# The second layer one slot later, other shares of picks, and PSUM copies with vectors innermost, in a DLRM tower kernel

### What does this kernel compute?

```python
e = jnp.stack([tbl_f[ids[:, f]] for f in range(26)], axis=1)      # 2048 x 26 x 128
sd = jnp.einsum('bfd,bd->bf', e, dense)
ss = jnp.einsum('bfd,bgd->bfg', e, e)
pairs = ss[:, iu, ju]                                             # 325 pairs, upper triangle
h = jnp.concatenate([dense, sd, pairs, dense], axis=1)            # 607 columns
h = jnp.maximum(h @ W_top1 + b_top1, 0.0)                         # 512
h = jnp.maximum(h @ W_top2 + b_top2, 0.0)                         # 256
y = h @ W_top3                                                    # 1
```

### Which lines change?

Layer one of tile t-1 runs behind the gram of slot t, layer two of tile t-2 behind gap A of slot t, and VectorE does layer three of tile t-2 behind its fold. The shares of the picks in the gaps are computed: five chunks instead of eighteen are left behind the gram, the rest goes ahead of it. Three rounds pick nine tables instead of ten and gather the tenth. The copies out of PSUM run with the vector as innermost index. In the first slots the table splits and loads come in another order, ScalarE keeps the turned pairs at the end of its slot, and held couples are kept in every slot.

```diff
@@ -40,7 +40,7 @@
 TILES_IN_ALL = 16
 ROUNDS_IN_ALL = TILES_IN_ALL // 2
-EXTRA = [4, 0, 0, 0, 0, 0, 0, 0]
+EXTRA = [4, 1, 0, 1, 0, 1, 0, 0]
 STREAM = [(r, i, c) for r in range(ROUNDS_IN_ALL) for i in range(NP - EXTRA[r]) for c in range(PARTS_OF[i])]
@@ -54,13 +54,35 @@
 IDS_BUFFERS = 2
+
 GAP_Z, GAP_A, GAP_B, GAP_C, GAP_D, GAP_E = range(6)
 GAPS = 6
-FIRST_SHARES = [16, 16, 16, 8, 0, 16]
-SHARES = [0, 6, 8, 8, 4, 18]
+AHEAD = 8
+BEHIND_FIRST_GRAM, BEHIND_GRAM = 16, 5
+ROUND_END = [sum(1 for (q, _, _) in STREAM if q <= r) for r in range(ROUNDS_IN_ALL)]
+
+
+def picks_before_gram(t):
+
+    r = t // 2
+    if r + 1 == ROUNDS_IN_ALL:
+        return len(STREAM)
+    return ROUND_END[r] + AHEAD + (t % 2) * (ROUND_END[r + 1] - ROUND_END[r]) // 2
+
+
+def shares_of(t):
+
+    behind = BEHIND_FIRST_GRAM if t == 0 else BEHIND_GRAM
+    if t == 0:
+        return [16, 16, 16, AHEAD, 0, behind]
+    n = picks_before_gram(t) - picks_before_gram(t - 1) - (BEHIND_FIRST_GRAM if t == 1 else BEHIND_GRAM)
+    n = max(n, 0)
+    return [0, n // 4, n // 4, n - n // 4 * 2 - n // 7, n // 7, behind]
+
+
 PICK_AT = [0]
 for _t in range(TILES_IN_ALL):
-    for _share in (FIRST_SHARES if _t == 0 else SHARES):
+    for _share in shares_of(_t):
         PICK_AT.append(min(PICK_AT[-1] + _share, len(STREAM)))
 GROUP = 4
@@ -103,11 +125,6 @@
         return len(UNITS)
     r, i, c = STREAM[at]
     return UNIT_AT[r, i, half_of(i, c)]
-
-
-def built_before_l3(t):
-
-    return min(units_used(t, GAP_B) + UNIT_BUFFERS, len(UNITS))
 def built_before_gram(t):
@@ -216,7 +233,7 @@
         pairs_ps = small[0:CHUNK, 0:CHUNKS * P].rearrange("p (c s) -> p c s", c=CHUNKS)
         pre2 = small[:, 0:H2]
         final_pairs = [gram[1][0:CHUNK, 0:P], gram[0][0:CHUNK, 0:(CHUNKS - 1) * P]]
-        final_pre1 = [pre1[:, 0, :], picked[0][:, 0, 0, :], picked[1][:, 0, 0, :], turned[1][:, 0, :]]
+        final_pre1 = [turned[0][:, 0, :], picked[0][:, 0, 0, :], picked[1][:, 0, 0, :], turned[1][:, 0, :]]
         idx_landed = sem("idx_landed")
         rowid_landed = sem("rowid_landed")
@@ -256,7 +273,7 @@
         def by_batch(v):
-            return v.rearrange("p (q j) v -> p v j q", j=4)
+            return v.rearrange("p (q j) v -> p j q v", j=4)
         def shifted_of(first, last):
@@ -332,16 +349,17 @@
             load_table(4)
             load_ids(2)
             load_table(5)
+            load_dense(1)
+            load_ids(3)
+            load_table(6)
             sp.dma_start(w1d2, w1_dense.rearrange("(a p) n -> p a n", a=2)).then_inc(w1d_landed, 16)
             sp.dma_start(w1p[:, :, :], w1_pairs.rearrange("(c p) n -> p c n", c=CHUNKS)).then_inc(w1p_landed, 16)
-            load_table(6)
             sp.dma_start(w2s[:, :, :], w2.rearrange("(c p) n -> p c n", p=P)).then_inc(weights_landed, 16)
             with nc.allow_non_contiguous_dma(reason="a few hundred words, once"):
                 sp.dma_start(b1s[:, :], b1.rearrange("(c p) -> p c", p=P)).then_inc(weights_landed, 16)
             sp.dma_start(b2s[:, :], on_all(b2)).then_inc(weights_landed, 16)
             sp.dma_start(w3s[:, :], on_all(w3.rearrange("n o -> (n o)"))).then_inc(weights_landed, 16)
-            load_dense(1)
-            asked = 3
+            asked = 4
             for t in range(TILES):
                 if 1 < t + 1 < TILES:
                     load_dense(t + 1)
@@ -386,7 +404,7 @@
                 if g == 0:
                     nc.scalar.copy(dense_t[t % 2][:, :], turned[n % 2][:, 0, :])
                 nc.scalar.copy(by_batch(vecs[t % 3][:, :, group[0]:group[-1] + 1]),
-                               turned[n % 2][:, 0:len(group), :].rearrange("p v (j q) -> p v j q", j=4)
+                               turned[n % 2][:, 0:len(group), :].rearrange("p v (j q) -> p j q v", j=4)
                                ).then_inc(turned_kept, 1)
             def keep_picked(n):
@@ -397,7 +415,7 @@
                 act.wait_ge(onehot_used, units_through(n))
                 low = VECS - 1 - members[-1]
                 for s in range(2):
-                    src = picked[n % 2][:, 0:len(members), s, :].rearrange("p v (j q) -> p v j q", j=4)
+                    src = picked[n % 2][:, 0:len(members), s, :].rearrange("p v (j q) -> p j q v", j=4)
                     last = nc.scalar.copy(by_batch(vecs[(2 * r + s) % 3][:, :, low:low + len(members)]), src)
                 last.then_inc(picked_kept, 1)
@@ -438,16 +456,16 @@
             def first_slot():
                 split_first(0)
                 split_first(1)
+                split_first(2)
                 act.wait_ge(zeroed, 1)
                 keep_ended(0, GAP_Z)
                 keep_turned(0, 0)
-                split_first(2)
+                split_first(3)
                 keep_turned(0, 1)
-                split_first(3)
+                split_first(4)
                 keep_ended(0, GAP_A)
-                split_first(4)
+                split_first(5)
                 keep_turned(0, 2)
-                split_first(5)
                 keep_turned(0, 3)
                 keep_ended(0, GAP_B, GAP_C)
                 for g in range(4, len(groups_of(0))):
@@ -456,17 +474,14 @@
                 keep_gram(act, nc.scalar.copy, 0, ACT_QUADRANTS, gram_kept_act)
                 keep_held(0, GAP_B, GAP_C, GAP_D)
                 pack(0)
+                keep_held(0, GAP_E)
                 split_first(6)
-                keep_held(0, GAP_E)
+                keep_pairs(0)
             def slot(t):
-                keep_pairs(t - 1)
                 keep_turned(t, 0)
                 keep_turned(t, 1)
                 keep_ended(t, GAP_A)
-                if t == 1:
-                    act.wait_ge(weights_landed, 16 * WEIGHT_DMAS)
-                relu_h1(t - 1)
                 keep_turned(t, 2)
                 keep_turned(t, 3)
                 keep_ended(t, GAP_B, GAP_C)
@@ -476,20 +491,24 @@
                     keep_turned(t, g)
                 keep_ended(t, GAP_D)
                 keep_gram(act, nc.scalar.copy, t, ACT_QUADRANTS, gram_kept_act)
-                if t % 2 == 0:
-                    keep_held(t, GAP_A, GAP_B, GAP_C, GAP_D)
+                keep_held(t, GAP_A, GAP_B, GAP_C, GAP_D)
                 if t == 1:
                     split_first(8)
-                    split_first(9)
                 pack(t)
+                if t == 1:
+                    act.wait_ge(weights_landed, 16 * WEIGHT_DMAS)
+                relu_h1(t - 1)
                 keep_ended(t, GAP_E)
                 keep_held(t, GAP_E)
+                if t == 1:
+                    split_first(9)
+                keep_pairs(t)
             def last_slot():
                 t = LAST
-                keep_pairs(t - 1)
                 keep_turned(t, 0)
                 keep_turned(t, 1)
+                keep_ended(t, GAP_A, GAP_B)
                 relu_h1(t - 1)
                 for g in range(2, len(groups_of(t))):
                     keep_turned(t, g)
@@ -588,27 +607,27 @@
             fold(0)
             for t in range(1, TILES):
-                built = built_before_gram(t - 1)
                 if t == 1:
                     dve.wait_ge(w1d_landed, 16)
                     nc.vector.tensor_tensor(w1d[:, :], w1d2[:, 0, :], w1d2[:, 1, :], ALU.add).then_inc(w1d_summed, 1)
                     split_last(6)
-                for u in range(built, built_before_l3(t)):
+                if t == 2:
+                    split_last(8)
+                    split_last(9)
+                for u in range(built_before_gram(t - 1), built_before_gram(t)):
                     build(u)
-                if t == 1:
+                    if t == 1 and u == built_before_gram(0) + 3:
+                        split_last(7)
+                if t == 2:
                     dve.wait_ge(weights_landed, 16 * WEIGHT_DMAS)
-                if t == 2:
-                    split_last(9)
-                layer3(t - 1)
-                if t == 1:
-                    split_last(7)
-                for u in range(max(built, built_before_l3(t)), built_before_gram(t)):
-                    build(u)
+                if t == LAST:
+                    layer3(t - 2)
+                    layer3(t - 1)
                 keep_blocks(t)
                 if t < LAST:
                     fold(t)
-                if t == 1:
-                    split_last(8)
+                    if t >= 2:
+                        layer3(t - 2)
             first = VECS_PER_CHUNK + SHIFTS
             dve.wait_ge(packed_ready, LAST)
@@ -653,6 +672,9 @@
             def layer2(t):
+                if t + 1 < LAST:
+
+                    pe.wait_ge(pairs_kept, t + 2)
                 for c in range(M1):
                     pe.wait_ge(h1_ready, t * M1 + (c + 1))
                     last = nc.tensor.matmul(pre2, h1[:, c, :], w2s[:, c, :], start=(c == 0), stop=(c == M1 - 1))
@@ -698,8 +720,8 @@
             def turn_pairs(t):
                 pe.wait_ge(packed_ready, t + 1)
-                if t > 0:
```

(22 more changed lines are left out.)

### Where does the old version spend its time?

How to read it: one execution, slowest core, us unless ns; L and a number is a source line. 1 busy time by engine, 2 the same in 40 slices (tenths; PEclk the granted TensorE clock), 3 DMA queues, 4 the chain that set the end, 5 groups by cost and what they waited for, 6 DMA issues and landing times.

```text
span 651.9 us, 10822 instructions
## 1 busy us (share of the span) xinstructions
PE 420.3 (64%) x4344; PEld 400.0 (61%) x4344; DVE 296.8 (46%) x856; ACT 213.1 (33%) x443; POOL 278.5 (43%) x268
## 2 busy tenths in 40 slices
PE   2267876658559383784838669384774838659375
PEld 2266865658559382784838558384774828559375
DVE  5174753437343360742547263462714627343222
ACT  2141442324234241332504134141342504234252
POOL 6664372362715435173551705426073461716200
PEclk9775787788978687796967979688795979968687
DMA  7585222430203211041120422202121221301000
GB/s 178 129 226 100 64 70 66 76 82 17 72 15 69 49 37 45 22 73 45 41 62 16 77 27 58 44 25 75 22 66 37 36 70 25 75 17 37 22 1 2
DMA packets 25350, 36.99 MB, mean 57 GB/s; under 512 B 6419, under 2 KB 19219, under 8 KB 25300
## 3 DMA queue, kind: packets, MB, share of 16 engines
q1 hardware_dynamic: 16852, 18.97, 15.7%
q0 software_dynamic: 8448, 17.32, 10.0%
HBM read 36.26 MB, written 0.01 MB: 56 GB/s over the span
## 4 chain that ended last, share of the span: by engine, by line
PE 34%; another core or an unknown queue 33%; ACT 12%; issue 8%; DVE 7%; DMA 3%; SPq 2%; DVEq 0%; ACTq 0%
PE picked L638 12%; PE gram L691 12%; ACT vecs L388 5%; DVE onehot L543 4%; PE pre L650 3%; PE turned L672 2%; DVE dots L559 2%; ACT late L424 2%; ACT blocks L281 2%; ACT vecs L401 2%; DMA idb<-in_picked_ids 1%; DMA vecs<-in_table 1%; PE small L704 1%; PE pre L647 1%
## 5 line engine op out<-in xcount | busy, mean ns | idle before, releaser
L369 POOL DMA_INDIRECT rows<-in_table,idx x264 | 278.3, 1054 | 329.5 <-PE turned L672 228.0
L638 PE MATMUL picked<-onehot,parts 125*128 125x256 f32 x1328 | 210.4, 316 | 132.6 <-DVE onehot L543 76.7
L638 PEld LDWEIGHTS picked<-onehot,parts 125*128 125x128 f32 x1328 | 190.4, 216 | 141.6 <-issue 77.0
L691 PE MATMUL gram<-vecs 128*59 128x54 f32 x2048 | 91.4, 267 | 83.1 <-ACT vecs L388 68.3
L691 PEld LDWEIGHTS gram<-vecs 128*59 128x59 f32 x2048 | 86.1, 184 | 90.1 <-ACT vecs L388 70.9
L543 DVE TENSOR_SCALAR onehot<-idb,rowid_small 125x256 fp32r<-125x256 int32 x384 | 111.2, 363 | 66.1 <-DMA idb<-in_picked_ids 39.7
L388 ACT COPY vecs<-turned 128x512 f32<-128x512 f32 (+1 forms) x82 | 72.9, 979 | 101.8 <-remote 51.6
L543 DVE TENSOR_SCALAR onehot<-idb,rowid_large 125x256 fp32r<-125x256 int32 x280 | 77.1, 355 | 18.7 <-remote 18.7
L401 ACT COPY vecs<-picked 128x256 f32<-128x256 f32 x76 | 40.7, 642 | 128.4 <-remote 98.0
L566 DVE TENSOR_TENSOR late<-small,b2s 128x256 f32<-128x256 f32 x16 | 6.8, 425 | 157.0 <-remote 99.3
L281 DVE COPY blocks<-gram 27x216 f32<-27x216 f32 x96 | 37.0, 386 | 80.0 <-PE gram L691 70.3
(11 more groups left out here) (55 smaller groups left out, 131.2 us busy)
## 6 DMA issues: line engine op xcount, KB each, us to landing
idb<-in_picked_ids SPq DMA_DIRECT2D x38, 256.0 KB
rows<-in_table,idx POOLq DMA_INDIRECT x264
vecs<-in_table SPq DMA_DIRECT2D x6, 448.0 KB
staged<-in_table SPq DMA_DIRECT2D x4, 560.0 KB
dense_rows<-in_dense SPq DMA_DIRECT2D x16, 64.0 KB
w1p<-in_w_pairs SPq DMA_DIRECT2D x1, 702.0 KB
late<-in_w_dense SPq DMA_DIRECT2D x1, 512.0 KB
w2s<-in_w SPq DMA_DIRECT2D x1, 512.0 KB
```

The source lines that it names most:

```text
L369: pool.indirect_dma_start(rows[:, n % ROW_BUFFERS, :], None, tables[f], bass.IndirectOffsetOnAxis(ap=idx[:, t, f:f + 1], axis=0),).then_in ...
L638: last = nc.tensor.matmul(dst, parts[i][:, c, a, :], onehot[u % UNIT_BUFFERS][:, c % half, :], start=(c == 0 and a == 0), stop=(c == PARTS ...
L691: last = nc.tensor.matmul(gram[n % 2][SLOTS * e:SLOTS * e + STATIONARY, k * WIDTH * VECS:(k + 1) * WIDTH * VECS], four[:, q, e:e + WIDTH, ...
```

### How fast was the old version?

| | |
|---|---|
| median of 3 runs | 654.33 us (647.3 to 654.84) |
| profiled execution | 653.7 us, its span 651.9 us |
| mean granted TensorE clock | 0.819 of full speed |
| PE busy | 420.3 us (64%) |
| VectorE busy | 296.8 us (46%) |
| ScalarE busy | 213.1 us (33%) |
| GpSimd busy | 278.5 us (43%), 264 gathers |
| L388, copies of turned vectors, 82 | 72.9 us, mean 979 ns |
| L401, copies of picked vectors, 76 | 40.7 us, mean 642 ns |
| L638, pick matmuls, 1328 | 210.4 us |

### What did the forecast say?

In middle slots no engine was full (TensorE 24 of about 38 us); after the gathers one chain ran through gram, fold, pack and picks to the next slot. Sum: 654 - 30 - 10 - 5 + 7, rounded to 618 us, range 580 to 645.

### What happened to the run time?

The edit saved 8.3% of the run time.

The changed kernel takes 598.64 us (median of 10 runs, 595.14 to 603.49) against 654.52 us before (10 runs): a ratio of 0.917, 95% interval 0.9131 to 0.921. The profiled execution of the changed kernel took 608.09 us, its span 606.3 us, 1.6% above the median, so differences of a few tenths of a microsecond between its slots and those of other kernels mean nothing.

The account below looks back on a forecast made before the run.

Parts of the forecast that it names:

- The tail term: Behind the gram: thirteen of eighteen picks move out, pairs turned about 2.4 us sooner, some 30 us over 14 slots.
- The wait of VectorE for the second layer: VectorE's waits of 99.3 and 57.7 us go; where one-hots were late behind them, about 10 us come back in seven slots.
- The copies: Copies with vectors innermost may save a few tenths of their 1 us each, perhaps 5 us on the path.
- The way in which the prediction saw the time turn slower: Short inner runs cost 0.5 us more on each of 82 turned copies; with six gathers, about 665 us; 0.07 for slower.
- the 8 us of TensorE that fewer picks save: Three rounds pick one table fewer: 60 matmuls of about 0.14 us go, 8 us of TensorE, partly hidden.
- the six gathers: Six gathers at 1.25 us come on GpSimd, adding 7.5 us.
- The assumption that the first part of the slot stays: Most of the slot before 301.63, where turned vectors reach ScalarE just behind the gathers, was assumed to stay.

Follow-up runs that it names:

- run 7: Not a run label: words from "the pack could have run 7 us earlier", about the pack in the kernel before.

### Why was the prediction right, and where its terms were off?

The prediction was 618 us, between 580 and 645; the kernel took 598.6 us against 654.5 us before.

**The main cause is the number of pick matmuls that stand behind the gram.** With the shares alone changed in the kernel before (5 chunks of picks behind each gram instead of 18), it took 603.2 us, 49 us less than the 652.2 us of the same kernel unchanged on that chip; with 18 chunks put back, the changed kernel took 639.9 us instead of 598.6. The change's other parts together bring 16 us without the new shares (from 655.9 us for the kernel before, measured beside it, to 639.9 us). On top of them they bring 5 us (603.2 to 598.6), and there the intervals of the ratios to before overlap (0.9146 to 0.9276 and 0.9131 to 0.921).

**The tail term was right as a mechanism and in size for the slots it named.** The prediction said that the turned pairs, held by 18 chunks of picks that waited for one-hots behind the fold, would come 2.4 us sooner and bring 30 us over 14 slots. From pack to the next slot's first turn a slot took 3.81 us before and takes 1.35 us now, 2.46 us less. That is 29.5 us over the twelve slots of tiles 2 to 13. The limit in the kernel before is plain in its order of work: there are four one-hot buffers of four or five chunks, 18 chunks run them empty, and VectorE refills them only after its fold, so TensorE waited 2.52 us for one-hots in the slot that the prediction read. The shorter tail is not all that the new shares gave, though. In the kernel before with the shares alone changed, 29 us of the gain lie behind the pack in these slots and 23 us ahead of the first gram block, a part that the prediction had left as it was. With the layers moved and 18 chunks kept, no one-hots are missing, but layer one and 36 matmuls in one piece still outlast the pack by 3.1 us.

**The wait of VectorE for the second layer was over-rated.** The prediction gave 10 us to taking it out of the way of the one-hots. The kernel before with only the shares changed still waits 139.0 of 157.0 us there and takes 603.2 us; the changed kernel with 18 chunks waits 17.4 us and takes 639.9 us. The changed kernel with the third layer put back in mid-slot, where VectorE waits for the second layer again, took 604.1 us against 598.6, with overlapping intervals, but its wait came to 23.3 us only. So 10 us are not found, and a few are not excluded. The largest waits of a page say little here: they stood beside a longer one.

**The copies were under-rated.** The prediction gave them 5 us; with the old order put back the kernel took 611.8 us, so they are worth 13 in the changed kernel. A copy of turned vectors fell from 979 to 569 ns on average. The way in which the prediction saw the time turn slower, short inner runs that cost more, did not happen. The new order writes runs of four neighbouring words to `vecs` and reads PSUM in steps of 512 bytes; the old one read PSUM in sequence and wrote in steps of 512 bytes (a batch row has 32 words in `vecs`, and the inner index stepped over four rows). The two sides were not varied apart, so the price is that of the pair.

**A term was missing: the first two slots.** They became 10.9 us shorter, 8.4 of it in tile 1. There ScalarE split the last table ahead of its pack, and that table landed late. Two rows of the kernel before's timeline show it:

```profile
119.13 1.26 ACT L379 CAST parts<-staged 125x1280 fp32r<-125x1280 f32 x1 [7.92 <-DMA staged<-in_table]
120.29 0.80 ACT L430 COPY packed<-dots 128x351 f32<-128x351 f32 x1
```

VectorE had folded by 112.87 (its last fold began at 111.88 and took 0.99), so the pack could have run 7 us earlier. The changed kernel packs first and splits the last table behind it. This was in the diff and in the timeline, and the sum had no term for it. That it is the order of these two calls was read from the traces; it was not run by itself.

**That the number came near is in part luck.** The prediction's terms, 654 - 30 - 10 - 5 + 7, make 616 and not 618, and the 8 us of TensorE that fewer picks save stand in none of them. Against what was measured, the copies were 8 us too small and the first two slots' 10.9 us were missing, which is as much as the 19 us between 618 and 598.6; but the 10 us for VectorE's wait were not found either, and hid a like amount on the other side. The terms also do not simply add: the other parts are worth 16 us without the new shares and 5 with them. The slower outcome that the prediction named, 665 us, counts the six gathers twice, since 618 has them already.

**The assumption that the first part of the slot stays held for the changed kernel, and two experiments say why.** The prediction assumed it because the gathers ended just ahead of the release of the gram. Up to the first gram block a slot took 27.29 us before and 27.34 after. Without the gathers of tiles 4 to 15 it took 13.70 us, and the kernel 439.7 us; with plain loads of as many bytes in their place also 13.70 us, and the kernel 432.8 us. TensorE's own work there fills 13.7 us, the indexed gathers make it 27.3. That is also why 13 more chunks in this part cost so little: in the changed kernel with 18 chunks behind the gram it took 26.05 us, with 5 behind it 27.34, 1.3 us more, while TensorE's busy time in it grows by 3.3 us (13.4 to 16.7, tiles 4 to 13).

**Six more gathers, three picked tables fewer.** That pair, forecast at plus 7.5 us and a part of 8 us less, was not run by itself. Slots with 17 gathers end their first part 1.1 us later than those with 16 in the profile (27.9 against 26.8 us), which agrees with one more gather at 1.25 us.

**What does not add up exactly.** The shares alone give 49 us, and all the rest of the change then at most some 5 more, though with it the first two slots are 17 us shorter (tile 2 begins at 111.0 instead of 128.5). The changed kernel's middle slots are 1.6 us longer than those of the old order with the new shares (36.23 against 34.60), 1.9 us of it ahead of the first block. One gather more in half of them explains about 0.5 us. The series of gathers also gets going 0.8 us later (see the last section); whether that carries through is not shown, and the rest is open.

### What carries over to other kernels?

Count what each engine still has in its list behind the last result that the next stage waits for; work that has no hurry (here one-hot picks) belongs ahead of that result, where the engine idles anyway. What must stay behind it should be no more than the buffers hold, if the engine that refills them is busy just then. Judge a long wait by whether another wait ends after it: a kernel that kept 139 of VectorE's 157 us of waiting was still 49 us faster. And look at one-off slots (the first, the second) by themselves, since one 7 us wait there is worth as much as half a microsecond in every other slot.

### What did the runs show of the hardware?

While indexed gathers run, the engines that wait for TensorE are released late, though the gathers write rows for the next tile. In the changed kernel's slot of tile 7:

```profile
295.38 1.04 PE L694 MATMUL turned<-ident,rows 128*128 128x128 f32 x8
...
296.18 4.55 PE L657 MATMUL picked<-onehot,parts 125*128 125x256 f32 x36
...
301.58 1.28 DVE L562 TENSOR_SCALAR onehot<-idb,rowid_small 125x256 fp32r<-125x256 int32 x4 [3.02 <-PE picked L657]
...
306.54 1.32 DVE L562 TENSOR_SCALAR onehot<-idb,rowid_small 125x256 fp32r<-125x256 int32 x4 [3.67 <-remote]
...
309.30 0.94 POOL L387 DMA_INDIRECT rows<-in_table,idx  x1 [0.30 <-issue]
...
313.11 0.38 ACT L406 COPY vecs<-turned 128x256 f32<-128x256 f32 x1 [5.60 <-remote]
...
316.58 4.99 PE L713 MATMUL gram<-vecs 128*59 128x54 f32 x128
```

The records have 36 pick matmuls done at 300.73, but VectorE, whose ids had landed long before and which waits only for their one-hot buffers, gets the next ones at 301.58, 306.54 and 312.91, and ScalarE's last turned copy starts at 313.11, though its transposes stand in the records at 309.37 to 310.00. The late signals of this series come in some 3 us after its last gather (309.30 + 0.94). In the slots without gathers, and in those with plain loads, every recorded signal of the turned and picked vectors comes within 0.02 us of the end of its record. The ends of matmuls in the records are modelled, so the trace doesn't tell whether the matmuls themselves were late or only their signals, and what a gather and TensorE share no run here shows.

Idle time also goes with a lower clock. The granted clock in this slot, by stretches (PEclk is the granted clock as a share of full speed, x the number of instructions):

```profile
core 0: us, PE busy (x) PEld busy (x) DVE busy (x) ACT busy (x) POOL busy (x), PEclk, DMA share, GB/s
296.00:300.00 4.00, 4.00 (x36) 4.00 (x35) 1.22 (x4) 1.17 (x2) 3.08 (x4) 1.00 0.72 109
300.00:304.00 4.00, 1.80 (x15) 1.53 (x13) 1.28 (x4) 0.00 (x0) 3.09 (x4) 1.00 0.20 50
304.00:308.00 4.00, 0.22 (x3) 0.08 (x1) 1.32 (x4) 1.04 (x2) 2.83 (x4) 0.60 0.18 49
308.00:312.00 4.00, 2.58 (x10) 2.20 (x10) 0.00 (x0) 0.00 (x0) 1.89 (x2) 0.50 0.47 92
312.00:316.00 4.00, 1.40 (x6) 1.43 (x7) 3.09 (x11) 0.93 (x3) 1.94 (x2) 0.50 0.15 39
```

After TensorE has run almost empty the clock stands at 0.50, the lower of its two levels (1.2 GHz), and the gram begins at it at 316.58; in the slots without gathers, where TensorE never pauses, it stays at 1.00 (2.4 GHz). Over tiles 4 to 13 TensorE is busy 16.7 us a slot ahead of the first block at a mean granted clock of 0.76, and 13.7 us for the same work at 1.00 without gathers. The Trainium skill says in "TensorE: Matmul & The Clock Gate", Part 1, that "the default state is throttled, and activity releases the throttle"; these rows agree.

The first gather of a series, in turn, ends late when VectorE works beside it. In the kernel before, at the start of tile 7's slot:

```profile
311.84 6.93 DVE L543 TENSOR_SCALAR onehot<-idb,rowid_small 125x256 fp32r<-125x256 int32 x26
...
315.84 3.75 POOL L369 DMA_INDIRECT rows<-in_table,idx  x1 [13.03 <-PE turned L672]
...
319.89 0.94 POOL L369 DMA_INDIRECT rows<-in_table,idx  x1 [0.30 <-issue]
```

The gather that follows GpSimd's pause takes 3.75 us instead of 0.94, and ends 0.82 us after VectorE's unbroken run of one-hots (318.77). In the kernel before this distance is 0.81 or 0.82 us in each of the slots of tiles 3 to 13, however long the run lasts, 0.4 or 2.9 us beyond the gather's start. That the run holds the gather up is read from this constant distance; no run tests it. Gathers that follow another one directly take 0.94 to 1.05 us there beside VectorE's work too (tiles 3 to 13), and the three that took 3 us each followed a pause of over 6 us. On average over tiles 2 to 13 the first one takes 2.49 us in the kernel before, 1.23 with 5 chunks behind its gram and 2.30 in the changed kernel, and the second one starts 3.81, 2.64 and 3.48 us after the slot. So 1.2 us of the 1.9 us that the first part lost with the new shares alone could come from here. That it did is not shown: in the changed kernel with the third layer in mid-slot the first gather takes 1.23 us and the second starts at 2.40, and the part up to the first block still lasts 27.27 us.
